# A selective-scan kernel: prelude projections issued ahead over five PSUM banks, output projections moved into the next chunk's scan, product ring cut from four banks to three

### What does this kernel compute?

```python
def _mamba_block(x, in_proj_w, conv_w, conv_b, x_proj_w, dt_proj_w, dt_proj_b, A_log, D, out_proj_w):
    xz = x @ in_proj_w
    xr, res = jnp.split(xz, 2, axis=-1)
    xr = silu(causal_conv4(xr) + conv_b)
    A = -jnp.exp(A_log)
    dt, Bm, Cm = jnp.split(xr @ x_proj_w, [DT_RANK, DT_RANK + D_STATE], axis=-1)
    delta = jax.nn.softplus(dt @ dt_proj_w + dt_proj_b)
    y = _selective_scan(xr, delta, A, Bm, Cm, D)   # h = exp(delta*A)*h + delta*B*x;  y = C.h + D*x
    return y * jax.nn.silu(res) @ out_proj_w
for i in range(N_LAYER):
    x = x + _mamba_block(_rmsnorm(x, norm_w[i]), ...)
```

### What was edited?

- In the prelude the order of TensorE's projections (x and dt of the four chunks) and of ScalarE's work on them is changed: x of chunk c + 1 is issued before dt of chunk c. The dt projection goes through five banks (6, 7, 0, 1, 2) instead of two, and all four gate projections follow at the end, in alternating groups of three banks. In block 2 VectorE takes the B and C rows of chunks 0 and 1 between convolutions.
- The output projection of chunk c - 1 (c = 1, 2, 3) is computed in chunk c's scan: its first half of the output channels in the second round, the other half in the last round but one. They go through bank 6, and VectorE adds each half to the residual between its scans. Only chunk 3's projection is left behind the last scan, in banks 3 and 4.
- To free bank 6, the ring of products has three banks instead of four.

```diff
--- before.py
+++ after.py
@@ -39,11 +39,12 @@
 A_LOG_MAX = 85.0
 UNITS = 2 * NJ
 D64 = 64
-H_GROUPS, A_SLOTS, BU_BANK, BU_BANKS = 6, 4, 3, 4
+H_GROUPS, A_SLOTS, BU_BANK, BU_BANKS = 6, 4, 3, 3
 LAG = 3
 ACT_PARTS = 7
-OUT_BANKS = ((3, 4), (5, 6), (0, 1), (2, 7))
-GATE_BANKS = (0, 0, 3, 0)
+OUT_BANK, LAST_BANKS = 6, (3, 4)
+GATE_BANKS = (3, 0, 3, 0)
+DT_BANKS = (6, 7, 0, 1, 2)
 
 
 E = 4
...
@@ -597,35 +602,45 @@
                     for m in range(NJ):
                         act.activation(gate[:, m, ck(c)], bn(GATE_BANKS[c] + m), ACT.Silu).then_inc(s_gate, 1)
 
+                def take_rows(c):
+
+                    if k < 2:
+                        act.wait_ge(s_bc_rows, NC * k + c + 1)
+                        act.activation(rows[0:2 * n + TOK_R, ck(c)], bank[0:2 * n + TOK_R, 4 + c % 2, :], ACT.Copy).then_inc(s_dt_sb, 1)
+                    else:
+                        act.wait_ge(s_dt_in, c + 1)
+                        act.activation(dt_low[k][0:1, ck(c)], bn(3, 1), ACT.Copy).then_inc(s_dt_sb, 1)
+
+                def relu_abs(c):
+
+                    for j in range(NJ):
+                        item = NJ * c + j
+                        b = DT_BANKS[item % len(DT_BANKS)]
+                        act.wait_ge(s_dt_proj, NJ * NC * k + item + 1)
+                        act.activation(delta[:, j, ck(c)], bn(b), ACT.Relu, bias=vec_sb[:, 2, k, j:j + 1])
+                        act.activation(soft[:, c, j], bn(b), ACT.Abs, bias=vec_sb[:, 2, k, j:j + 1]).then_inc(s_dt_x, 1)
+
                 take_xr(0)
                 take_xr(1)
                 take_xr(2)
                 silu_u(0)
                 take_xr(3)
                 silu_u(1)
-                for c in range(NC):
-
-                    if k < 2:
-                        act.wait_ge(s_bc_rows, NC * k + c + 1)
-                        act.activation(rows[0:2 * n + TOK_R, ck(c)], bank[0:2 * n + TOK_R, 4 + c % 2, :], ACT.Copy).then_inc(s_dt_sb, 1)
-                    else:
-                        act.wait_ge(s_dt_in, c + 1)
-                        act.activation(dt_low[k][0:1, ck(c)], bn(3, 1), ACT.Copy).then_inc(s_dt_sb, 1)
-                    if c < 2:
-                        silu_u(c + 2)
-
-                    for j in range(NJ):
-                        item = NJ * c + j
-                        act.wait_ge(s_dt_proj, NJ * NC * k + item + 1)
-                        act.activation(delta[:, j, ck(c)], bn(6 + item % 2), ACT.Relu, bias=vec_sb[:, 2, k, j:j + 1])
-                        act.activation(soft[:, c, j], bn(6 + item % 2), ACT.Abs, bias=vec_sb[:, 2, k, j:j + 1]).then_inc(s_dt_x, 1)
-                    if c == 1:
-                        log_exp((0, 1))
-                        take_gate(0)
+                take_rows(0)
+                take_rows(1)
+                silu_u(2)
+                relu_abs(0)
+                take_rows(2)
+                silu_u(3)
+                relu_abs(1)
+                take_rows(3)
+                log_exp((0, 1))
+                relu_abs(2)
+                relu_abs(3)
                 act.wait_ge(s_a_log, k + 1)
                 act.activation(a_sb[k][:], a_sb[k][:], ACT.Exp).then_inc(s_a_mat, 1)
                 log_exp((2, 3))
-                for c in range(1, NC):
+                for c in range(NC):
                     take_gate(c)
                 act.wait_ge(s_gate, NJ * NC * (k + 1))
 
@@ -844,11 +859,13 @@
 
                 for c in range(NC):
                     convolve(c)
+                    if k == 2 and c >= 2:
+                        take_bc(c - 2)
                 dve.wait_ge(s_spread, NC * (k + 1))
                 for j in range(NJ):
                     dve.tensor_scalar(diag[:, j, :], ident[:], vec_sb[:, 1, k, j:j + 1], None, ALU.mult).then_inc(s_diag, 1)
                 if k == 2:
-                    for c in range(NC):
+                    for c in range(2, NC):
                         take_bc(c)
                 log1p(0)
                 log1p(1)
@@ -874,6 +891,11 @@
 
                 dve.wait_ge(s_bt, k + 1)
                 link(dve.memset(bank[:, 7, 0:UNITS], 0.0))
+
+                def add_out(c, half, b):
+
+                    dve.wait_ge(s_outproj, 2 * (NC * k + c) + half + 1)
+                    dve.tensor_tensor(resid[:, half, ck(c)], resid[:, half, ck(c)], bn(b, CH), ALU.add).then_inc(s_resid_half[half], 1)
 
                 def carry(s, i, done):
 
@@ -910,13 +932,12 @@
                                         carry(s + (i - 1), 1 - i, UNITS * (base + 1))
                                 if c and end == "first" and i == 0 and u_ == UNITS - 1:
                                     take_y(c - 1)
+                                if c and i == 1 and (end, u_) in (("first", UNITS - 1), ("last", 1)):
+                                    add_out(c - 1, int(end == "last"), OUT_BANK)
                     pair_steps(dve, pairs, scan_dve)
                 take_y(NC - 1)
-                for c in range(NC):
-                    dve.wait_ge(s_outproj, NC * k + c + 1)
-                    first, second = OUT_BANKS[c]
-                    dve.tensor_tensor(resid[:, :, ck(c)], resid[:, :, ck(c)], bank[0:CH, first:second + 1:second - first, :],
-                                      ALU.add).then_inc(s_resid, 1)
+                for half in range(2):
+                    add_out(NC - 1, half, LAST_BANKS[half])
 
             norm_dve(3, 1e-5, None, xn=xf, out=xhat)
             dve.wait_ge(f_var, 1)
...
@@ -1110,13 +1132,10 @@
 
                 def project_gate(c):
 
-                    if c == 2:
-                        pe.wait_ge(s_dt_sb, NC * (k + 1))
-                        if k == 2:
-                            pe.wait_ge(s_bc_sb, NC)
-                    elif c:
-
-                        pe.wait_ge(s_gate, NJ * (NC * k + (c + 1) // 2))
+                    if c == 1:
+                        pe.wait_ge(s_dt_x, NJ * NC * (k + 1))
+                    elif c >= 2:
+                        pe.wait_ge(s_gate, NJ * (NC * k + c - 1))
                     for m in range(NJ):
                         ins = project(c, NJ + m, GATE_BANKS[c] + m)
                     ins.then_inc(s_gate_in, 1)
@@ -1129,7 +1148,7 @@
                             pe.wait_ge(s_xr, item - 2)
                         project(c, m, item % 3).then_inc(s_xr_in, 1)
                 pe.wait_ge(s_xr, NJ * NC * (k + 1))
-                for c in range(NC):
+                def project_x(c):
 
                     pe.wait_ge(s_u, NJ * (NC * k + c + 1))
                     if c >= 2:
@@ -1147,19 +1166,31 @@
                             ins = pe.matmul(bn(3, 1), w_x_sb[k][:, j, G:G + 1], u[:, j, ck(c)], start=j == 0, stop=j == NJ - 1)
                         ins.then_inc(s_dt_in, 1)
 
+                def project_dt(c):
+
                     pe.wait_ge(s_dt_sb, NC * k + c + 1)
                     for j in range(NJ):
                         item = NJ * c + j
-                        if NJ * NC * k + item >= 2:
-                            pe.wait_ge(s_dt_x, NJ * NC * k + item - 1)
+                        if NJ * NC * k + item >= len(DT_BANKS):
+                            pe.wait_ge(s_dt_x, NJ * NC * k + max(0, item + 1 - len(DT_BANKS)))
+                        b = DT_BANKS[item % len(DT_BANKS)]
                         if k < 2:
                             w, low = w_dt_sb[2 * n:2 * n + R, k, j * P:(j + 1) * P], dt_low[k][2 * n:2 * n + R, ck(c)]
-                            pe.matmul(bn(6 + item % 2), w, low, start=True, stop=True, tile_position=(2 * n, 0)).then_inc(s_dt_proj, 1)
+                            pe.matmul(bn(b), w, low, start=True, stop=True, tile_position=(2 * n, 0)).then_inc(s_dt_proj, 1)
                         else:
-                            pe.matmul(bn(6 + item % 2), ones[0:1, :], dt_low[k][0:1, ck(c)], start=True, stop=True).then_inc(s_dt_proj, 1)
-                    if c == 1:
-                        project_gate(0)
-                for c in range(1, NC):
+                            pe.matmul(bn(b), ones[0:1, :], dt_low[k][0:1, ck(c)], start=True, stop=True).then_inc(s_dt_proj, 1)
+
+                project_x(0)
+                project_x(1)
+                project_dt(0)
+                project_x(2)
+                project_dt(1)
+                project_x(3)
+                project_dt(2)
+                project_dt(3)
+                if k == 2:
+                    pe.wait_ge(s_bc_sb, NC)
+                for c in range(NC):
                     project_gate(c)
                 pe.wait_ge(s_gate, NJ * NC * (k + 1))
                 pe.wait_ge(s_dt_x, NJ * NC * (k + 1))
@@ -1197,6 +1228,17 @@
                                         start=first, stop=last, tile_position=(0, D64 * half), skip_group_check=True)
                     ins.then_inc(s_ysum, 1)
 
+                def project_out(c, half, j, b):
+
+                    if b == OUT_BANK and half and j == 0:
+                        pe.wait_ge(s_resid_half[0], NC * k + c + 1)
```

(41 more changed lines are left out.)

### What did one profiled run look like?

The page is one execution under the profiler, slowest core; times in us unless marked ns, Lnnn a source line. Parts: engine busy times, 40 slices in busy tenths (PEclk is TensorE's granted clock), DMA queues, the critical chain, the costliest instruction groups (busy, mean ns, idle before and its releaser), DMA issues.

```text
span 2848.5 us, 42774 instructions
## 1 busy us (share of the span) xinstructions
PE 2453.9 (86%) x11674; PEld 1064.9 (37%) x11674; DVE 2236.8 (79%) x2608; ACT 2040.8 (72%) x3299; POOL 1538.4 (54%) x845
## 2 busy tenths in 40 slices
PE   5888988888899788888888888885599989999998
PEld 2244433444433444444444444433232222222233
DVE  4689966799955899999999999957288778888422
ACT  1799955899826999999999999932226556666720
POOL 2289951599902899999999999934300000000000
PEclk9799998899998999999999999995769999999999
DMA  3212100322002111211211111120320010000000
GB/s 54 58 51 68 46 19 0 94 58 59 31 0 55 50 37 37 59 35 37 59 35 35 37 37 36 35 52 0 113 87 6 12 29 12 6 7 0 1 0 22
DMA packets 64881, 104.53 MB, mean 37 GB/s; under 512 B 15852, under 2 KB 23023, under 8 KB 64688
## 3 DMA queue, kind: packets, MB, share of 16 engines
q1 hardware_dynamic: 62320, 95.47, 12.1%
q0 software_dynamic: 2464, 7.87, 1.3%
HBM read 77.20 MB, written 16.52 MB: 33 GB/s over the span
## 4 chain that ended last, share of the span: by engine, by line
PE 48%; ACT 22%; DVE 13%; issue 12%; DMA 3%; SPq 1%; ACTq 1%; DVEq 1%; POOL 0%; POOLq 0%
ACT region L647 12%; PE bank L1212 8%; ACT weights L671 7%; DVE region L902 7%; PE bank L1329 7%; PE bank L1196 6%; PE bank L1358 5%; PE bank L1342 5%; PE bank L1108 3%; PE bank L1229 2%; PE bank L1448 2%; PE bank L1399 1%; PE bank L1141 1%; DVE region L827 1%; DMA spare<-c_row 1%
## 5 line engine op out<-in xcount | busy, mean ns | idle before, releaser
L498 POOL TENSOR_TENSOR region<-region,c_row 128x1024 f32<-128x1024 f32 x576 | 1249.2, 2205 | 52.1 <-DVE region L902 50.7
L902 DVE TENSOR_TENSOR_SCAN region<-weights,state,bank 128x512 f32<-128x512 f32 x864 | 1028.6, 1260 | 23.2 <-PE bank L1212 21.1
L647 ACT ACTIVATE region<-scratch,spare 128x384 f32<-128x384 f32 x1344 | 794.6, 607 | 11.6 <-PE bank L1212 10.5
L1212 PE MATMUL bank<-ident,region 128*128 128x128 f32 x4608 | 641.6, 283 | 157.3 <-ACT region L647 146.9
L1212 PEld LDWEIGHTS bank<-ident,region 128*128 128x128 f32 x4608 | 502.6, 143 | 641.3 <-DVE region L902 474.9
L1196 PE MATMUL bank<-region,fold 128*64 128x512 f32 x2304 | 632.7, 629 | 30.9 <-DVE region L868 26.5
L986 DVE TENSOR_REDUCE max_part<-bank 128x1 f32<-128x512 f32 x768 | 478.3, 683 | 129.4 <-PE bank L1329 128.9
L732 ACT ACTIVATE scratch<-bank 128x1024 f32<-128x1024 f32 x384 | 372.9, 1021 | 230.3 <-PE bank L1358 230.1
L671 ACT ACTIVATE weights<-scratch,a 128x512 f32<-128x512 f32 x576 | 410.5, 713 | 11.4 <-DVE region L902 11.0
L671 ACT ACTIVATE weights<-spare,a 128x512 f32<-128x512 f32 x576 | 412.4, 716 | 3.4 <-DVE region L902 3.3
L902 DVE TENSOR_TENSOR_SCAN region<-weights,bank 128x512 f32<-128x512 f32 x288 | 328.3, 1202 | 30.0 <-PE bank L1212 22.0
(11 more groups left out here) (200 smaller groups left out, 1787.5 us busy)
## 6 DMA issues: line engine op xcount, KB each, us to landing
c_row<-c_rows SPq DMA_DIRECT2D x384, 128.0 KB, 2.8
spare<-region SPq DMA_DIRECT2D x12, 384.0 KB, 6.3
scratch<-region SPq DMA_DIRECT2D x12, 384.0 KB, 6.8
delta_rows<-region SPq DMA_DIRECT2D x6, 768.0 KB, 4.1
spare<-delta_rows SPq DMA_DIRECT2D x6, 768.0 KB, 8.1
scratch<-delta_rows SPq DMA_DIRECT2D x6, 768.0 KB, 8.3
qk_parts<-scratch SPq DMA_DIRECT2D x12, 384.0 KB
qk_parts<-region SPq DMA_DIRECT2D x12, 384.0 KB
```

The costliest lines, as they stand in the source:

```text
L498: pool.tensor_tensor(group[:, :, 0:CK], group[:, :, 1:CK + 1], c_row[:, i, :].unsqueeze(1).broadcast_to([P, 2, CK]), ALU.mult).then_inc(s_ ...
L647: act.activation(bu_t[:, i, b, :, m, :], dtu_t[:, 4 * c + b], ACT.Copy, scale=b_t[:, bass.ds(s * 2 + ((4 * c + b) * n + 2 * i + m), 1)]).t ...
L902: dve.tensor_tensor_scan(h_slot[:, NJ * i + j, half, 1:CK + 1], a_slot[:, (UNITS * i + u_) % A_SLOTS, :], bn(BU_BANK + (UNITS * i + u_) % ...
L1212: ins = pe.transpose(bank[:, BU_BANK + (UNITS * i + u_) % BU_BANKS, b * P:(b + 1) * P], bu_t[:, i, b, u_].rearrange("p n d -> p (n d)"), i ...
```

### How fast was the old version?

| | |
|---|---|
| time, median of 3 runs (lowest to highest) | 2843.19 us (2843.05 to 2844.39) |
| the profiled execution: its time, its span | 2850.3 us, 2848.5 us |
| mean granted TensorE clock | 0.931 |
| busy: TensorE, VectorE, ScalarE, GpSimd | 86%, 79%, 72%, 54% |
| output projection L1229 (all of it) | 144 records, two for each product, median 592 ns |
| scan L902 with a carried state (chunks 1 to 3) | x864, mean 1260 ns |
| GpSimd's product with C, L498 | x576, mean 2205 ns |
| gating of a chunk by VectorE, L868, after the last scan of block 0 | 1.77 us on the chain |

### What was predicted before the run?

The prediction took engines waiting in turn to bound block ends and preludes, and full engines the scans. Its terms summed as 2843 - 51 - 26 + 27 = 2793 us; it expected 2794 us, range 2762 to 2824.

### Faster or slower?

Faster: a run takes 1.0% less time than it did.

| | before | after |
|---|---|---|
| time, median (lowest to highest), 5 runs each | 2844.39 us (2843.05 to 2850.62) | 2819.77 us (2810.77 to 2828.59) |
| ratio after / before, 95% interval | | 0.9895 (0.9873 to 0.9918) |
| profiled span | 2848.5 us | 2818.0 us |
| busy: TensorE, VectorE, ScalarE, GpSimd | 86, 79, 72, 54% | 88, 80, 72, 55% |

The change made the kernel 24.6 us faster; the forecast was 49.

What follows compares the result with a forecast made beforehand.

Steps and rivals of the forecast that it cites:

- The end of a block: Behind each block's last scan: the 29.9 us chain falls to about 13, 17 us less a block, 51 in three.
- The prelude: Before the scans: of ScalarE's 11.4 us of waits 8.5 go in each block, 26 us less in all.
- The halves inside the scans: Inserted half projections, 3.1 us each on TensorE with about 1 free: 1.5 us each, 27 us more for 18.
- The additions on VectorE: In the scans: adding a half projection costs VectorE about 0.7 us, within the 1.5 us taken for each half.
- The ring of three: Product banks in the scans: 2.4 us between release and next use fit two units and a sum (2 us); cost nothing.
- The strongest way to a slower kernel: In the scans: three banks make each of 192 rounds 0.45 us longer, 86 us lost, about 2879 us; slower 0.09.

### Why the prediction held in direction and range, and missed half of the gain

The kernel went from 2844.4 to 2819.8 us, a ratio of 0.9895 (0.9873 to 0.9918). The forecast was 2794 us with a range of 2762 to 2824: faster, and inside the range, but 49 us of gain were forecast and 25 measured. The main cause of the outcome: removing three output projections from behind each block's last scan took 50 us off the chain and the new order of the prelude 16, and the halves of those projections, queued inside the scans, put 41 back.

- **The end of a block (forecast 51 us less) was right.** The three ends, from the last scan to the last square of the next norm, took 106.2 us before and 56.0 after. What is left behind the last scan is GpSimd's last product (2.19 us), the last sums, the gating (1.77) and one projection of 12 records; the time from the last scan to the next norm's first matmul in block 0 went from 29.9 to 14.3 us.
- **The prelude (forecast 26 us less) was sized too large.** It gave 15.7 us in the profiled executions, and alone, in the kernel before, about 17 (ratio 0.9939). The forecast added up three waits of ScalarE, 11.4 us, and let 8.5 of them go in each block. The waits for the x projection did shrink (4.01 and 3.57 to 1.30 us in block 0). ScalarE finished the softplus 14.3 us earlier than before (119.65 against 133.96 us). But the first gate was no longer taken in the middle of the prelude. All four now come after the last softplus, six banks hold only two of them, and TensorE can compute the third only when ScalarE has loaded its table and read the first. TensorE waited 2.46 us for that and then took 13.64 us for the last 24 records, 0.57 each at a granted clock of 0.77, where 36 in a row had taken 18.20, 0.51 each at 0.88. So ScalarE waits 7.11 and 3.58 us for gates, where it had waited 3.83 for one, and the block gained 6.4 us. The step that failed is to count the waits that go without asking what the moved gate projections now wait for. This is read from the timeline; no run moved the first gate back.
- **The halves inside the scans (forecast 27 us more, 1.5 each) were sized too small.** The scans grew by 41.1 us, 2.3 for each of 18 halves. VectorE's idle time before the scans with a carried state rose by 26.6 us (from 23.2 to 49.8), and the additions took 12. The forecast read 1 us of free time per round from a steady stretch, in which TensorE was busy 181.64 of 210 us. The halves don't stand there. In the trace TensorE works in the order of its program, so a half holds up the transposes behind it, which VectorE's next scans need. The two rounds differ:
  - The last round but one also has the D term (six records for D*x, 2.74 us). VectorE's waits in a chunk's last two rounds rose from 12.5 to 30.4 us over the nine chunks, 2.0 for each half, at a granted clock of 1.00. In chunk 1 of block 2 they were 1.83 us before and 2.71, 0.46 and 0.52 after.
  - In the second round TensorE has just waited 2.16 us for VectorE's gating. The waits there rose from 8.6 to 17.4 us, 1.0 for each half, and they go with the clock. In three of the nine chunks it stayed at 1.00 over the next 7 us, and VectorE waited 0.67 us. In the other six it was 0.55 to 0.76, and VectorE waited 2.3 to 3.7 us. In chunk 1 of block 2, 3.6 us ran at 0.53, the half's first product took 2.02 us and not 1.10, and VectorE waited 1.86 and 0.46 us. Before, the clock was as low at this place, but without a half VectorE waited only 0.49 us.
- **That this is the cause was shown by moving the records.** With each half spread over three rounds, one product in each, the scans took 1445.6 us instead of 1475.3, the idle time fell to 27.3 us and the ratio to 0.9783. The records and the additions are all still there; what changed is their number in a round, the rounds, and where the additions stand, which weren't tried apart.
- **The additions on VectorE (0.7 us each) were sized right and priced wrong.** One takes 0.68 us, but with those of chunks 0 to 2 cut to 8 of 512 columns, which leaves most of the residual's update out, the scans were only 3.6 us shorter and VectorE's idle time before them 5.6 us longer. With the halves spread VectorE waits 27.3 us, hardly more than before, and the additions are of the size of what is left: 18 times 0.66 is 12 us, and these scans are 11.4 us longer than before.
- **The ring of three was given nothing, and cost nothing.** The strongest way to a slower kernel was that the ring makes each round 0.45 us longer. With the new prelude and three banks, and no projection in the scans, the scans took 1429.5 us, against 1436.1 with four. With the change complete and four banks in the ring, the ratio was 0.9899, against 0.9895 with three. The forecast reasoned that a bank is released 2.4 us before its next use and that a unit pair and a sum take 2; these times agree with it. It left out that the ring also sets how long TensorE waits at a gating: 2.16 us with three banks, 2.54 to 3.34 with four. With the halves in the scans, VectorE's waits with four banks were 7.2 us longer in the second rounds and 4.4 shorter in the last two of each chunk.

The prediction priced each inserted piece by an average round. The places that were chosen for it are those in which VectorE already waited: the second round and the last two of each chunk held 21.1 of its 23.2 us of idle time before.

### What carries over to other kernels?

Work that is moved from a serial end into a loop in which three engines are full is paid by the free time of the very round it is put in. Look at the in-order queue ahead of and behind the insertion, at the waits and at the granted clock there, and not at the stretch's average; if it doesn't fit, put one piece in each of several rounds. And when a wait in a chain of banks and table loads is removed, follow who needs the freed thing next, since part of it may come back there.

### What did the runs show of the hardware?

- **A small VectorE operation with both inputs in SBUF ended only when GpSimd's operation ended.** The carry of 128x6 elements took 0.14 us with one operand in PSUM and 1.78 us in the median with both in SBUF. 138 of the 144 took over 0.4 us, and each of these ended 0.02 to 0.03 us after a GpSimd operation. The scans with such carries took 1654.1 us, and 1477.7 with the same four-bank ring and one operand of the carry in PSUM. The Trainium skill (SBUF — State Buffer, section "SBUF: two separate sides") calls the port pair that VectorE and GpSimd share "an exclusive lock, not a bandwidth split", taken by VectorE operations with two SBUF inputs; this trace agrees with that rule. The scans, which read one input from PSUM, ran beside GpSimd's products: in a stretch of 180 us of the kernel after, VectorE was busy 179.79 us and GpSimd 180.00.
- **TensorE's clock often fell after waits of about 2 us.** At the nine gatings inside the scans of each kernel TensorE waits for VectorE. With three banks in the ring the wait was 2.16 us; in four kernels, 13 of 36 such waits left the granted clock at 1.00 over the next 7 us. With four banks it was 2.54 to 3.34 us, and none of 27 in three kernels did (0.55 to 0.79). At the end of block 0 of the kernel with the new prelude alone TensorE had waited 2.34 us before 24 closing records; they took 12.24 us at a mean granted clock of 0.86. With a ring of three it had waited 1.85 us, and the same records took 10.54 us at 1.00. But the kernel after, with waits of 1.85 and 1.86 us 5 us apart, took 7.05 us for 12 records, 0.59 each at 0.76, so the shorter wait isn't always without cost. The Trainium skill (TensorE: Matmul & The Clock Gate, section "What's actually happening") names 1.2 GHz as the level of an idle engine; the means of 0.53 in the scan and 0.86 here lie between that level and 2.4 GHz.
- **A ring of three banks was faster than one of four in the kernel with the new prelude alone.** The medians differ by 8 us and the profiled executions by 13.1. Of these 3.4 us are the closing records at full clock at the end of blocks 0 and 2 (1.7 each), and 6.6 us lie in the scans. There VectorE's waits behind the gatings fell from 10.8 to 4.0 us, as TensorE's waits went from 2.54 to 3.14 us down to 2.16, and in four of nine the clock stayed at 1.00, where with four banks it never did. That the clock is the reason is read from these traces and wasn't tried apart.

TensorE's timelines before the closing projection and the granted clock, with four banks (first two fences) and with three:

```profile
395.09 12.24 PE L1251 MATMUL bank<-region,w_out_sb 128*96 128x512 f32 x24 [2.34 <-DVE region L915]
```

```profile
395.00:407.30 12.30, 12.21 (x26) 4.36 (x26) 0.03 (x1) 0.00 (x0) 2.17 (x1) 0.86 0.01 1
```

```profile
387.38 10.54 PE L1251 MATMUL bank<-region,w_out_sb 128*96 128x512 f32 x24 [1.85 <-DVE region L915]
```

```profile
387.30:398.00 10.70, 10.62 (x26) 3.98 (x28) 0.02 (x1) 0.00 (x0) 2.17 (x1) 1.00 0.01 2
```
